# FFN results normed straight out of PSUM, with no copy in SBUF between

## What was changed

The copy is taken out. VectorE takes the moments from the PSUM bank, ScalarE's norm reads the bank and writes `ffn_raw`, and the bank is given back by the norm. The norm takes over the copy's wait for the add of the result before, and its place in the list of operations that keep their order. GpSimd's add waits for the bank to be given back, and the semaphore `ffn_ready` goes. The table of windows and VectorE's slack are changed too, and so the order of the work on all engines.

```diff
--- before.py
+++ after.py
@@ -48,14 +48,14 @@
 
 PERIOD = 205000.0
 WINDOWS = {
-    "project": [(-0.463, -0.354), (-0.309, -0.260)],
+    "project": [(-0.463, -0.354), (-0.369, -0.320)],
     "values": [(-0.031, 0.257), (0.031, 0.081)],
     "maxima": [(-0.407, 0.783), (-0.407, 0.783)],
-    "scores": [(0.004, 0.274), (0.400, 1.000)],
-    "context": [(0.173, 0.576), (0.677, 1.250)],
+    "scores": [(-0.002, 0.274), (0.400, 1.000)],
+    "context": [(0.173, 0.508), (0.522, 1.095)],
     "ffn": [(0.402, 0.939), (1.052, 1.430)],
 }
-SLACK = {"PE": 22.0, "ACT": 256.0, "DVE": 33.0, "Pool": 410.0, "SP": 922.0, "FFN": 60000.0}
+SLACK = {"PE": 22.0, "ACT": 256.0, "DVE": 41.0, "Pool": 410.0, "SP": 922.0, "FFN": 60000.0}
 TAIL = {"PE": 205.0, "ACT": 140.0, "DVE": 125.0, "Pool": 95.0, "SP": 100.0}
 SWITCH = 95.0
 TILES = {"pv": "128x32", "ckv": "128x64", "k": "64x128", "v": "64x128"}
@@ -64,20 +64,20 @@
 FOLD_FROM, FOLD_STEP = -0.40, 0.02
 FIRST_LOADS = (-0.80, -0.30)
 AT_ENDS = {
-    ("context", 0, 0): (0.274, 0.751), ("ffn", 0, 0): (0.280, 1.167), ("project", 0, 0): (0.006, 0.026),
-    ("scores", 0, 0): (0.419, 0.485), ("values", 0, 0): (0.577, 0.612), ("context", 0, 1): (0.466, 0.941),
+    ("context", 0, 0): (0.274, 0.748), ("ffn", 0, 0): (0.280, 1.167), ("project", 0, 0): (0.006, 0.026),
+    ("scores", 0, 0): (0.419, 0.485), ("values", 0, 0): (0.829, 0.864), ("context", 0, 1): (0.466, 0.941),
     ("ffn", 0, 1): (1.015, 1.488), ("project", 0, 1): (-0.364, 0.026), ("scores", 0, 1): (0.398, 0.999),
     ("values", 0, 1): (-0.077, 0.000), ("project", 1, 0): (-0.797, -0.488), ("project", 1, 1): (-0.441, -0.397),
-    ("context", 3, 0): (-0.010, 0.137), ("ffn", 3, 0): (0.468, 1.443), ("project", 3, 0): (-0.799, -0.449),
-    ("scores", 3, 0): (0.097, 0.304), ("values", 3, 0): (0.097, 0.233), ("context", 3, 1): (0.385, 0.917),
-    ("ffn", 3, 1): (0.817, 1.380), ("project", 3, 1): (-0.419, -0.399), ("scores", 3, 1): (0.348, 0.948),
+    ("context", 3, 0): (-0.010, 0.137), ("ffn", 3, 0): (0.468, 1.443), ("project", 3, 0): (-0.714, -0.364),
+    ("scores", 3, 0): (0.097, 0.289), ("values", 3, 0): (0.193, 0.329), ("context", 3, 1): (0.385, 0.917),
+    ("ffn", 3, 1): (0.817, 1.393), ("project", 3, 1): (-0.338, -0.318), ("scores", 3, 1): (0.348, 0.948),
     ("values", 3, 1): (0.216, 0.410),
 }
 
 ENGINE = {
     "xt": "PE", "q": "PE", "ckv": "PE", "k": "PE", "v": "PE", "sa": "PE", "mt": "PE", "st": "PE", "pv": "PE",
     "wo": "PE", "x2t": "PE", "gu": "PE", "dn": "PE", "wq": "PE", "wug": "PE", "wd": "PE",
-    "xt copy": "ACT", "hi": "ACT", "ckv copy": "ACT", "v copy": "ACT", "exp": "ACT", "x2": "ACT", "x2t copy": "ACT", "tanh": "ACT", "dn copy": "ACT", "out norm": "ACT",
+    "xt copy": "ACT", "hi": "ACT", "ckv copy": "ACT", "v copy": "ACT", "exp": "ACT", "x2": "ACT", "x2t copy": "ACT", "tanh": "ACT", "out norm": "ACT",
     "wq copy": "ACT", "max hi": "ACT", "max cast": "ACT", "wug scale": "ACT", "wd scale": "ACT", "minus": "ACT",
     "ln1 sums": "DVE", "ln1 norm": "DVE", "mid": "DVE", "row": "DVE", "join": "DVE", "max rest": "DVE",
     "turn": "DVE", "back": "DVE", "wo add": "DVE", "lna sums": "DVE", "lna add": "DVE", "lnx sums": "DVE", "gate": "DVE",
@@ -211,7 +211,7 @@
         "xt": 436, "q": 1714, "ckv": 862, "k": 430, "v": 433, "mt": 109, "wo": 1724,
         "x2t": 436, "gu": 857, "dn": 862, "wq": 3448, "wug": 1714, "wd": 1714,
         "xt copy": 495, "hi": 495, "ckv copy": 280, "v copy": 495, "x2": 984,
-        "x2t copy": 495, "tanh": 495, "dn copy": 495, "out norm": 984, "wq copy": 495, "wug scale": 590,
+        "x2t copy": 495, "tanh": 495, "out norm": 984, "wq copy": 495, "wug scale": 590,
         "wd scale": 744, "ln1 sums": 1680, "ln1 norm": 1290, "mid": 1060, "join": 176, "max hi": 250, "max rest": 280, "max cast": 250, "max low": 450, "turn": 1250, "back": 660,
         "wo add": 1380, "lna sums": 270, "lna add": 1580, "lnx sums": 1680, "gate": 610, "up": 610, "dn sums": 900,
         "mix": 2300, "signs": 1300, "minus": 250, "low": 1110, "mask": 637, "ln1 root": 1427, "lna root": 1900,
@@ -250,7 +250,7 @@
 
     kind, rest = op[0], op[1:]
     name = {"xt copy": "xt", "ckv copy": "ckv", "v copy": "v", "row": "sa", "max rest": "mt", "exp": "st",
-            "wo add": "wo", "x2t copy": "x2t", "dn copy": "dn",
+            "wo add": "wo", "x2t copy": "x2t", "out norm": "dn",
             "wq copy": "wq", "wug scale": "wug", "wd scale": "wd"}.get(kind)
     if name:
         return (name,) + rest
@@ -396,15 +396,13 @@
         return [("gate",) + rest, ("gu",) + rest + (GU_PARTS - 1,)] + ([] if first else [("dn",) + before + (TC // 2 - 1, DN_PARTS - 1)])
     if kind == "dn":
         return [("up", b, a, JT - 1)] + ([("wd fold", FOLDS[1] - 1)] if first else [])
-    if kind == "dn copy":
-        other = [("add", b, a, rest[2] - 1)] if rest[2] else [] if first else [("add",) + before + (TC // 2 - 1,)]
-        return [("dn",) + rest + (DN_PARTS - 1,)] + other
     if kind == "dn sums":
-        return [("dn copy",) + rest]
+        return [("dn",) + rest + (DN_PARTS - 1,)]
     if kind == "lnf root":
         return [("dn sums",) + rest]
     if kind == "out norm":
-        return [("lnf root",) + rest]
+        other = [("add", b, a, rest[2] - 1)] if rest[2] else [] if first else [("add",) + before + (TC // 2 - 1,)]
+        return [("lnf root",) + rest] + other
     if kind == "add":
         return [("out norm",) + rest]
     raise KeyError(kind)
@@ -451,7 +449,7 @@
     if kind == "gu":
         return {1: [("tanh",) + rest[:3], ("gate",) + rest[:3]], 3: [("up",) + rest[:3]]}.get(rest[3], [])
     if kind == "dn":
-        names = ("dn copy", "dn sums", "lnf root", "out norm", "add", "out")
+        names = ("dn sums", "lnf root", "out norm", "add", "out")
         return [(name,) + rest[:3] for name in names] if rest[3] == DN_PARTS - 1 else []
     if kind == "wq":
         return [("wq copy",)]
@@ -459,7 +457,7 @@
 
 
 IN_ORDER = ("exp", "row", "hi", "mid", "low", "tanh", "gate", "up", "mask", "turn", "back", "wo add", "max hi", "max rest", "max cast", "max low", "max load", "out",
-            "store", "wug scale", "wd fold", "add", "x2", "dn copy")
+            "store", "wug scale", "wd fold", "add", "x2", "out norm")
 
 
 class Plan:
@@ -722,7 +720,6 @@
         ctx_ready = sem("ctx_ready")
         x2_ready = sem("x2_ready")
         tanh_ready = sem("tanh_ready")
-        ffn_ready = sem("ffn_ready")
         out_ready = sem("out_ready")
         dve_done = sem("dve_done")
 
@@ -937,7 +934,7 @@
                     root("lnf", slice(TC * a + 2 * p, TC * a + 2 * p + 2), 4 * n)
                 if kind == "add":
                     b, a, p = rest_
-                    pool.wait_ge(ffn_ready, turn[("out norm",) + rest_] + 1)
+                    wait_taken(pool, "dn", b, a, p)
                     tiles = xr[:, a, 2 * p:2 * p + 2, :].rearrange("p t d -> p (t d)")
                     nc.gpsimd.tensor_tensor(tiles, tiles, ffn_raw[:].rearrange("p t d -> p (t d)"), ALU.add)\
                       .then_inc(out_ready, 1)
@@ -1042,19 +1039,15 @@
                         wait_taken(act, "gu", b2, a2, (jt - 2) % JT, 1)
                     nc.scalar.activation(tanh_g[:, jt % 2], psum[place(*step)[0]][:], ACT.Tanh, scale=scales_ug[:, JT + jt:JT + jt + 1])\
                       .then_inc(tanh_ready, 1)
-                if kind == "dn copy":
+                if kind == "out norm":
                     b, a, p = rest_
                     wait_past(act, out_ready, n)
-                    nc.scalar.activation(ffn_raw[:].rearrange("p t d -> p (t d)"), src[:], ACT.Copy)\
-                      .then_inc(psum_taken[bank], 1)
-                if kind == "out norm":
-                    b, a, p = rest_
                     act.wait_ge(rooted["lnf"], 4 * (turn[("lnf root",) + rest_] + 1))
                     for i in range(2):
                         at = slice(TC * a + 2 * p + i, TC * a + 2 * p + i + 1)
-                        last = nc.scalar.activation(ffn_raw[:, i], ffn_raw[:, i], ACT.Identity,
+                        last = nc.scalar.activation(ffn_raw[:, i], src[:, D * i:D * (i + 1)], ACT.Identity,
                                                     bias=shift["lnf"][:, at], scale=rstd["lnf"][:, at])
-                    last.then_inc(ffn_ready, 1)
+                    last.then_inc(psum_taken[bank], 1)
 
         @block.vector
         def _(dve):
@@ -1220,9 +1213,9 @@
                       .then_inc(psum_taken[bank], 1)
                 if kind == "dn sums":
                     b, a, p = rest_
-                    wait_taken(dve, "dn", b, a, p)
+                    wait_filled(dve, "dn", b, a, p)
                     for i in range(2):
-                        last = moments("lnf", TC * a + 2 * p + i, ffn_raw[:, i])
+                        last = moments("lnf", TC * a + 2 * p + i, psum[place("dn", b, a, p)[0]][:, D * i:D * (i + 1)])
                     done = step_done(last)
```

## The computation

```python
x = x + _layernorm(attn(_layernorm(x)))     # c_q, q, c_kv, k, v, causal softmax, W_O, b_O
x = x + _layernorm(ffn(_layernorm(x)))

def ffn(x):                                 # 4096 tokens of 256, INTER = 1024
    x = fwht(x * SU_ug) / SCALE
    x_up = x @ W_up.T * (Wscale_ug[:INTER] * SCALE)
    x_gate = x @ W_gate.T * (Wscale_ug[INTER:] * SCALE)
    x = jax.nn.silu(x_gate) * x_up
    x = fwht(x * SU_dp) / SCALE
    return x @ W_down.T * (Wscale_dp * SCALE)
```

## Baseline

| | before |
|---|---|
| median of 3 runs | 924.81 us (924.74 to 925.3) |
| the profiled execution's own time, its span | 925.15 us, 923.4 us |
| TensorE matmul busy | 892.0 us (97%) x4856 |
| VectorE busy | 646.8 us (70%) x1488 |
| ScalarE busy | 466.8 us (51%) x923 |
| GpSimd busy | 231.1 us (25%) x379 |
| granted TensorE clock, whole span | 0.997 |
| chain that ended last | PE 89%, DVE 4%, ACT 2%, issue 2% |

### Its profile

The page is one execution under the profiler, slowest core; times in us unless marked ns, Lnnn a source line. Parts: engine busy times, 40 slices in busy tenths (PEclk is TensorE's granted clock), DMA queues, the critical chain, the costliest instruction groups (busy, mean ns, idle before and its releaser), DMA issues.

```text
span 923.4 us, 13756 instructions
## 1 busy us (share of the span) xinstructions
PE 892.0 (97%) x4856; PEld 451.7 (49%) x4856; DVE 646.8 (70%) x1488; ACT 466.8 (51%) x923; POOL 231.1 (25%) x379
## 2 busy tenths in 40 slices
PE   5999999999999999999999999999999999999996
PEld 3444444445554654446544474445544465334745
DVE  4469997688867767687798685667887666662431
ACT  2345655564555165555664427564664537656221
POOL 3634332101332132232242122210231122111302
PEclk9999999999999999999999999999999999999998
DMA  8995214011210002672134101340220001000000
GB/s 239 326 277 182 59 52 138 18 35 55 63 35 1 1 25 73 196 232 77 33 101 149 35 13 35 105 136 2 65 86 2 2 1 47 1 2 1 12 11 23
DMA packets 72698, 68.05 MB, mean 74 GB/s; under 512 B 9011, under 2 KB 72115, under 8 KB 72627
## 3 DMA queue, kind: packets, MB, share of 16 engines
q1 hardware_dynamic: 72086, 66.65, 23.4%
q10 hardware_dynamic: 544, 0.52, 0.2%
HBM read 37.40 MB, written 29.36 MB: 72 GB/s over the span
## 4 chain that ended last, share of the span: by engine, by line
PE 89%; DVE 4%; ACT 2%; issue 2%; DMA 1%; SPq 1%; POOL 1%; POOLq 0%; DVEq 0%; ACTq 0%
PE psum_X L1413 24%; PE psum_V L1380 14%; PE psum_X L1330 13%; PE psum_X L1360 12%; PE psum_X L1427 12%; PE psum_X L1393 3%; PE psum_X L1285 3%; DVE row_max L1097 2%; PE psum_X L1336 2%; PE psum_X L1253 2%; ACT probs L1021 1%; DMA wug<-w_up_t 1%; PE psum_X L1301 1%; PE psum_X L1263 1%; PE psum_X L1288 1%
## 5 line engine op out<-in xcount | busy, mean ns | idle before, releaser
L1021 ACT ACTIVATE probs<-psum_X 128x512 f32<-128x512 f32 (+1 forms) x608 | 315.7, 576 | 207.7 <-PE psum_X L1360 197.8
L1413 PE MATMUL psum_X<-late,wug 128*128 128x512 f32 x512 | 249.4, 597 | 2.1 <-ACT late L1035 1.2
L1330 PE MATMUL psum_X<-k_stack,q_stack 96*128 96x512 bf16 (+3 forms) x768 | 208.4, 327 | 2.2 <-ACT probs L1021 1.2
L1360 PE MATMUL psum_X<-q_stack,k_stack 99*128 99x512 bf16 (+3 forms) x768 | 202.5, 326 | 1.6 <-ACT probs L1021 0.8
L1097 DVE TENSOR_REDUCE row_max<-psum_X 128x1 f32<-128x512 f32 (+3 forms) x224 | 137.6, 661 | 31.7 <-PE psum_X L1336 28.0
L927 POOL TENSOR_SCALAR_AFFINE_SELECT probs<-probs 128x512 f32<-128x512 f32 x128 | 83.2, 654 | 278.8 <-ACT probs L1021 278.6
L1100 DVE TENSOR_REDUCE row_max<-psum_X 128x1 f32<-128x512 f32 x192 | 125.4, 681 | 36.9 <-PE psum_X L1330 36.4
L1380 PE MATMUL psum_V<-probs,v_ones 128*32 128x512 f32 (+3 forms) x1536 | 143.8, 492 | 2.4 <-POOL probs L927 1.1
L1103 DVE CUSTOM_DVE_ANT_0 psum_X<-psum_X,mask 128x384 f32<-128x384 f32 (+1 forms) x192 | 116.0, 645 | 31.9 <-PE psum_X L1330 31.0
L1413 PEld LDWEIGHTS psum_X<-late,wug 128*128 128x128 f32 x512 | 92.6, 190 | 71.2 <-issue 54.3
L1427 PE MATMUL psum_X<-wd,hT 128*128 128x256 f32 x512 | 126.2, 380 | 0.9 <-DVE hT L1219 0.9
(11 more groups left out here) (92 smaller groups left out, 668.5 us busy)
## 6 DMA issues: line engine op xcount, KB each, us to landing
k_stack<-k_scratch SPq DMA_DIRECT2D x30, 384.0 KB, 4.4
q_stack<-q_scratch SPq DMA_DIRECT2D x24, 384.0 KB, 4.7
q_scratch<-parts SPq DMA_DIRECT2D x16, 384.0 KB, 3.1
k_scratch<-parts SPq DMA_DIRECT2D x16, 384.0 KB, 3.0
xr<-x SPq DMA_DIRECT2D x8, 512.0 KB, 3.8
q_scratch<-parts SPq DMA_DIRECT2D x16, 256.0 KB, 3.1
k_scratch<-parts SPq DMA_DIRECT2D x16, 256.0 KB, 3.2
out<-xr SPq DMA_DIRECT2D x16, 256.0 KB, 2.1
```

The lines of the kernel that those rows point to most:

```text
L1021: nc.scalar.activation(probs[:, slot, h:h + heads, columns], scores, ACT.Exp, scale=DH ** -0.5)\
L1330: last = nc.tensor.matmul(dst[:, keys * i:keys * (i + 1)], q_stack[0:KS, a, head + i, P * qt - CH * a:P * (qt + 1) - CH * a], k_stack[0:KS ...
L1360: last = nc.tensor.matmul(dst[:, width * i:width * (i + 1)], k_stack[0:KM, head + i, P * kt:P * (kt + 1)], q_stack[0:KM, a, head + i, colu ...
L1413: last = nc.tensor.matmul(psum[bank][:], wug[:, c, j0:j0 + P], x2T[:, c, :], start=(c == 0), stop=(c == DT - 1))
```

## Measured

About level: a run takes 0.44% more time than it did.

The changed kernel took 929.71 us (928.21 to 931.78, six runs) against 925.22 us for the kernel before: a ratio of 1.0044, 95% interval 1.0033 to 1.0055. It is slower by 4.5 us, outside the predicted range of 921.0 to 926.6 us.

The account below looks back on a forecast made before the run. TensorE was taken to bound the kernel where the change acts. The last chain gave 924.8 - 0.6 = 924.2 us; with zero to 1.5 us for held banks and -0.5 us for order, it predicted 923.9 us, range 921.0 to 926.6.

Parts of the forecast that it names:

- the order: New order of work on all engines: could win or lose a few idle TensorE microseconds; taken as -0.5 us, a guess.
- few idle microseconds: TensorE: 99.61 of 100 us busy from 200 to 300 us; most idle time said to lie in the first 60 us.
- Held banks: PSUM banks of the sixteen FFN results, held 3 to 4 us longer, until the norm ends: zero to 1.5 us lost.
- the slower rival: Held banks starve scores, TensorE loses about 0.2 us or more per result, worse order: 927.5 us; chance of slower 0.19.
- The moved windows and slack: Changed window table and larger VectorE slack, named as the new order of work; priced within its guessed -0.5 us.
- The other fifteen copies: ScalarE copies of 597 ns before the last one: no matmul needs ScalarE sooner, so no gain was priced.
- The tail: Chain after the last down matmul: without the copy, statistics start at about 915.05 instead of 915.68 us, -0.63 us.
- The assumption that PSUM reads no slower: Statistics and norm in the last chain: VectorE and ScalarE assumed to take as long from PSUM as from `ffn_raw`.

## Looking back

### Why the prediction was wrong

**Main cause.** The loss is the order of the work that the planner makes from the new rules and tables, and not the bank that is held while the kernel runs. The changed kernel is 4.5 us slower (929.71 against 925.22 us). Two comparisons show the cause.

- In the kernel before, copy and tables untouched, only the return of the bank was moved from the copy to the norm: 932.31 us, 0.6% slower. When only the planner believed in that later return, and the kernel itself freed the bank at the copy, it still took 932.65 us. The later return costs by what the planner does about it.
- With the changed kernel's order and banks kept, but each FFN result copied and its bank freed at once as before, the kernel took 933.54 us, 8.2 us more than the 925.29 us of the kernel before in that comparison. With the copies kept and the bank held until the norm it took 933.84 us. Leaving the copies out gives back 3.8 us and ends at the measured 929.71.

**The step that failed: the order was given -0.5 us, as a guess.** The prediction reasoned that TensorE had few idle microseconds, so a new order could win or lose only a few, and took a small gain. With the copies in it the new order cost 8.2 us; even with the relief of ScalarE counted in, everything but the tail came to +5.1 us (4.5 + 0.6). TensorE's idle time bounds what can be won, not what can be lost. Nor was it placed as stated: of 31.4 us idle, 11.7 lie in the first 60 us, which is not most of it, 8.4 in the tail and 11.3 between. In the changed kernel the idle time ahead of the tail grew by 3.0 us, in waits of at most 0.9 us apart from those for loads: 0.6 to 2.2 us for VectorE to give back banks of row maxima, 1.1 to 2.4 us for masks on GpSimd. Another 1.5 us of the profiled execution is a stretch of half clock.

**Held banks, priced at 0 to 1.5 us as waits while the kernel runs.** The length was right: in the last chain the bank is free at 923.40 + 1.02 = 924.42 us, 3.9 us after its last matmul, where it was 0.6. As a wait while the kernel runs it costs nothing that can be measured: 932.31 us held and 932.65 us freed early in one order, 933.84 and 933.54 us in the other. So the 0 to 1.5 us holds as a number, but the prediction left out that the bank's lifetime is an input of the planner. A later return, and nothing else, raised the time by 0.6% (interval 0.44 to 0.77%).

**The sum and the slower rival.** The terms of the prediction, 924.2 with 0 to 1.5 and -0.5 us, give 923.7 to 925.2 us; the 923.9 us stands near the low end, and nothing says why. The slower rival, 927.5 us from held banks that starve the scores and from a worse order, had the direction. Its worse order is what came, and by more than it said; its starving by held banks is what the two pairs above rule out.

**The moved windows and slack, taken as part of that guess.** Their price depends on the plan. Without the copy they repair: the old tables took 935.0 us and the new ones 929.71, which brings back just over half of 9.7 us. For a kernel that keeps the copy they are worse than the old ones (928.52 against 925.29 us). So the 4.5 us cannot be shared out in one way: with the old tables first, dropping the copy costs 9.7 us and the new tables win 5.3; with the new tables first, they cost 3.2 us and dropping the copy about 1 more. Either way it is the order.

**"The other fifteen copies lie in time that ScalarE has to spare."** Wrong as well, to the kernel's advantage. ScalarE is busy for half of the span, yet with sixteen copies of 0.6 us in it the changed kernel's order took 3.8 to 4.1 us more. In two profiled executions, both with one low-clock stretch near 700 us, it is 931.8 - 928.3 = 3.5 us. Only 0.6 us of it is the tail. The rest presumably comes from work that the copies push back. The traces do not show which: TensorE's waits for ScalarE come to 6.4 us with the copies and 6.3 without. The copies were put into an order planned without them, so 4 us is their price there and not in general. With the old tables and the later return, leaving them out bought nothing (935.0 us without, 932.31 us with them): there the planner made another order.

**The tail, priced at -0.63 us: right.** The statistics begin 0.04 us behind the last matmul instead of 0.65 us. The assumption that PSUM reads no slower held: a pair of statistics takes 0.76 us where it took 0.75, and the mean norm takes 558 ns from PSUM where it took 594 ns from `ffn_raw`. The Trainium skill, "VectorE: DVE Perf Modes", section on the TRN2 errata, gives ScalarE a fixed cost 52 cycles smaller for a PSUM source than for an SBUF source, 43 ns by an estimate with that page's 1.2 GHz. This trace agrees in direction and roughly in size, with 36 ns. The same table of that page of the Trainium skill has VectorE's fixed cost larger by 62 cycles for a PSUM source. The statistics here do not show that (mean 419 against 415 ns), and the measurement decides.

**Open.** Why the planner's order is dear on the chip is shown only in part. Cleanest is the kernel with nothing but the later return, whose profiled execution, like that of the kernel before, had the full clock up to its tail: the span grew by 6.2 us (923.4 to 929.6), TensorE's idle time by 3.5 us and its busy time by 2.7 us, for the same matmuls. In the changed order with copies (931.8 us) it is 4.1 us idle, about 1.5 us of low clock and 2.8 us of busy time. The busy time at full clock can be short pauses that the rows do not show: matmuls of 512 columns start 0.22 us apart in the timelines (551.08, 551.30 and 551.51 us in the kernel with nothing but the later return) but are counted as busy for 0.38 us each, so that by our estimate the first 0.16 us of a pause counts as busy. That was not tested. Nor was the old order with the copy left out, which would have shown the copies' price in the order before; by reasoning alone, the late return would close a circle of waits there.

### What to carry to other kernels

Where a program plans its own order, a change of a buffer's lifetime is a change of the schedule: judge it with the order held fixed (move only the signal, let the plan believe the old or the new lifetime) before you price it by what an engine saves. In a kernel that keeps TensorE 97% busy, a small saving off the critical path is easily outweighed by a reordering, so ask first whether the lists of the engines stay the same. And an engine that is busy half of the time can still be worth relieving: sixteen copies on such an engine were worth 3.8 us in one fixed order, although in another plan leaving them out won nothing.

### What the runs showed of the hardware

The granted clock can fall to half with no long idle stretch just ahead of it. In the changed kernel TensorE was 76% busy from 692 to 700 us, no single wait above 0.60 us, and was then granted 1.2 GHz for a little over 3 us. Such a stretch cost about 1.5 us: sixteen matmuls took 3.19 us instead of 1.71, and in two kernels of the same order four matmuls took 3.47 us instead of 1.98. Two stretches made 3.0 us between the spans of those two kernels (932.6 and 929.6 us). Executions of the kernel before differ by as much, 925.2 us at a mean clock of 0.997 and 926.7 us at 0.996.

Whether a stretch comes varies from execution to execution. Waits do not decide it alone: four matmuls behind the same waits of 0.21, 0.52 and 0.56 us ran at half clock in one profiled execution and at full clock in the other, and with a single table entry put back one execution went through the spot near 700 us at full clock behind two of the three waits. The Trainium skill, "TensorE: Matmul & The Clock Gate", section "A second HAM failure mode: psum-queue depth-cycling", says that frequent short idle pieces between groups of matmuls can make the clock swing. The stretch near 700 us agrees with that, but no run here shows that an order with more short waits gets more such stretches.
